# Reordering the per-image gate stage of a fused convolution and Fourier block kernel

### What is the reference?

```python
# layer 0
h = einsum('bchw,oc->bohw', x, pw1_w) + pw1_b
gap = h.mean(axis=(2, 3))
hid = relu(gap @ fc1_w.T + fc1_b)
scores = sigmoid(hid @ fc2_w.T + fc2_b)
idx = top_k(scores, 128)                      # mask: 1.0 at these channels
h = relu(h)
offsets = tanh(h.mean(axis=(2, 3)) @ off_w.T + off_b).reshape(B, 3, 2)
conv_in = (h * mask)[:, :128]
for i, (ksz, base) in enumerate([(3, dw3), (5, dw5), (7, dw7)]):
    scale, shift = sigmoid(offsets[:, i, 0]), tanh(offsets[:, i, 1])
    w = base[:128][None] * (1.0 + scale) + shift
    outs.append(dw_conv(conv_in, w, ksz))     # depthwise
out = einsum('bchw,oc->bohw', concat(outs), pw_w[:, :384]) + pw_b + x
# layer 1, on out
x_proj = einsum('bchw,mc->bmhw', out, w_in)   # 16 maps
f = fftshift(fft2(x_proj))
# histogram of |f| by angle -> two peak angles -> gain map of 0.8, 1.0, 1.2
x_enh = ifft2(ifftshift(f * gain)).real
result = out + einsum('bmhw,cm->bchw', x_enh, w_out)
```

### Which lines change?

The computed values stay the same sums and products, in another order. The offsets come right after the means; the tap tables are made in four pieces (channels 0 to 7, 8 to 41, 42 to 105, 106 to 127), of which the first two in the gate and the last two between the first groups of the convolution. The dense layers run beside the first taps; the ranking and the pointwise weights run at the convolution's end. `columns_back` runs after chunks 26 to 29 of stage A in two PSUM banks, `rows_back` between the steps of the gate. ScalarE makes one of the four pieces of the first `side` copy in the gate and three in stage C. Column vectors are broadcast by the matmul's operand instead of by copies. Cut to its core:

```diff
 XQ = 3 * NCH
-FD, FA = 42, 3
-OFFSETS, ADDED, LOW0, LOW1 = 26, 32, 39, 41
+FD, FA = 40, 3
+MEANS, OFFSETS, GAP, ADD, LOW, HIDDEN, SCORES, RANK = 6, 7, 8, (15, 17, 22, 24), (16, 20, 23, 25), 19, 21, 33
+TAPCH = (0, 8, 42, 106, P)
...
+        tapw = [slice(a * GROUPS, b * GROUPS) for a, b in zip(TAPCH, TAPCH[1:])]
...
+        tap_sum = [yst2[:, tapw[0]], yst2[:, tapw[1]], *free]
...
-                sp.dma_start(tap_sum[1], t["taps"][:, TAPS0:TAPS]).then_inc(taps_in, 16)
+                first = slice(0, tapw[1].stop)
+                sp.dma_start(yst2[:, first], t["taps"][:, first]).then_inc(first_taps_in, 16)
...
-                sp.wait_ge(hb_ready, n * NCH + (NCH + CX))
-                sp.sem_inc(passed["sp"], 1)
-                sp.wait_ge(x_used, n * XQ + (CX + NCH))
-                sp.sem_inc(passed["sp"], 1)
-                sp.dma_start(tap_sum[0], t["taps"][:, 0:TAPS0]).then_inc(taps_in, 16)
-                sp.dma_start(pwT, t["pwT"]).then_inc(taps_in, 16)
+                if onehots:
+                    sp.wait_ge(l_pe, (n - 1) * LP + 15)
+                    sp.sem_inc(passed["sp"], 1)
+                for i in (2, 3):
+                    sp.dma_start(tap_sum[i], t["taps"][:, tapw[i]]).then_inc(taps_in, 16)
...
-                if gated:
-                    sp.wait_ge(fc_dve, n * FD + FD)
-                    sp.sem_inc(passed["sp"], 1)
...
                     if g == 1:
+                        sp.wait_ge(v_ready, n * NV + NV)
+                        sp.sem_inc(passed["sp"], 1)
+                        sp.dma_start(pwT, t["pwT"]).then_inc(pw_in, 16)
+                        sp.wait_ge(fc_dve, n * FD + LOW[3])
+                        sp.sem_inc(passed["sp"], 1)
...
+            def phase_a(n, enhance):
+
+                last = J4 - 2 if enhance else J4 - 1
+                with act.Fori(0, last) as j:
                     for s in range(4):
                         relu_chunk(n, j, s)
                         high_input(n, j + (s + 2) // 4, (s + 2) % 4)
-                for s in range(4):
-                    relu_chunk(n, J4 - 1, s)
-                    if s < 2:
-                        high_input(n, J4 - 1, s + 2)
+                for c in range(last * 4, NCH):
+                    relu_chunk(n, c // 4, c % 4)
+                    if c + 2 < NCH:
+                        high_input(n, (c + 2) // 4, (c + 2) % 4)
+                    if enhance and c >= NCH - 4:
+                        columns_back(n - 1, c - (NCH - 4))
...
-            def phase_b(n):
-
+            def high_table(n, i, at):
+                act.wait_ge(fc_dve, n * FD + ADD[i])
+                S.copy(wtap[:, tapw[i]], tap_sum[i]).then_inc(taps_high, 1)
+
+            def phase_b(n, enhance):
+
+                act.wait_ge(lo_done, n * NCH + (NCH + C2))
+                act.sem_inc(passed["act"], 1)
+                side_piece(0, 0, 0)
+                if enhance:
+                    rows_back(n - 1, 0)
                 act.wait_ge(fc_dve, n * FD + OFFSETS)
                 S.activation(offt[:, :], off[:, :], ACT.Tanh).then_inc(fc_act, 1)
                 act.wait_ge(fc_act, n * FA + 1)
                 S.activation(th[:, 0:3], offt[:, 0:3], ACT.Tanh, scale=0.5).then_inc(fc_act, 1)
                 S.activation(th[:, 3:6], offt[:, 3:6], ACT.Tanh).then_inc(fc_act, 1)
-                act.wait_ge(lo_done, n * NCH + (NCH + C2))
-                act.sem_inc(passed["act"], 1)
-                for w in range(4):
-                    side_piece(0, 0, w)
-                for i in range(2):
-                    act.wait_ge(fc_dve, n * FD + (ADDED + 1 + i))
-                    S.copy(wtap[:, i * TAPS0:TAPS0 + i * (TAPS - TAPS0)], tap_sum[i]).then_inc(taps_high, 1)
+                if enhance:
+                    rows_back(n - 1, 1)
+                    rows_back(n - 1, 2)
+                high_table(n, 0, 1)
+                if enhance:
+                    rows_back(n - 1, 3)
+                high_table(n, 1, 2)
...
+            def conv_block(n, jj, i, more, tables=False):
...
+                    if tables and g % 2:
+                        high_table(n, 2 + g // 2, 3)
                     if more or i == 0:
                         side_piece(jj * 2 + (i + 1), 1 - i, g)
 
             def phase_c(n):
                 high_taps(n, 0, 0)
+                side_piece(0, 0, 1)
                 high_taps(n, 1, 1)
-                with act.Fori(0, J4 // 2 - 1) as jj:
+                side_piece(0, 0, 2)
+                side_piece(0, 0, 3)
+                conv_block(n, 0, 0, True, True)
+                conv_block(n, 0, 1, True)
+                with act.Fori(1, J4 // 2 - 1) as jj:
                     for i in range(2):
                         conv_block(n, jj, i, True)
                 for i in range(2):
...
+            def add_shifts(n, i):
+                if i == 0:
+                    dve.wait_ge(first_taps_in, n * 16 + 16)
+                    dve.sem_inc(passed["dve"], 1)
+                if i == 2:
+                    dve.wait_ge(taps_in, n * 32 + 32)
+                    dve.sem_inc(passed["dve"], 1)
+                part = tap_sum[i].rearrange("p (c g) -> p c g", g=GROUPS)
+                step(V.tensor_tensor(part, part, shifts[:, :].unsqueeze(1).to_broadcast(list(part.shape)), ALU.add))
+                assert steps[0] == ADD[i], (i, steps)
+
+            def low_table(n, i):
+                dve.wait_ge(taps_high, n * 4 + (i + 1))
+                low = wtap[P // 2:P, tapw[i]]
+                step(V.tensor_tensor(low, tap_sum[i][P // 2:P], low, ALU.subtract))
+                assert steps[0] == LOW[i], (i, steps)
+
...
                 dve.wait_ge(xh_done, n * NCH + NCH)
-                fc(V.tensor_reduce(xsum[:, :], xs[:, :, :], AX.X, ALU.add))
-                fc_products(1)
-                fc(V.scalar_tensor_tensor(out=gap[:, :], in0=ps[7][:, 0:KH], scalar=1.0 / PIX, in1=k["b1col"][:],
-                                          op0=ALU.mult, op1=ALU.add))
-                fc_products(2)
...
                 dve.wait_ge(hsum, n + 1)
-                fc(V.tensor_tensor(hdiag, ps[5][:, :].rearrange("p (t c) -> p t c", c=P),
...
                 step(V.tensor_scalar(g2s[:, 0:1], g2[:, 0:1], 1.0 / (PW1_SCALE * PIX), None, ALU.mult))
-                fc(V.tensor_scalar(g2s[:, 1:2], g2[:, 1:2], 1.0 / PIX, None, ALU.mult))
-                for i in range(KH):
-                    fc(V.tensor_scalar(g2b[:, i, :], ones[:, :], g2s[:, i:i + 1], None, ALU.mult))
-                assert steps[0] == 15, steps
...
+                step(V.tensor_scalar(g2s[:, 1:2], g2[:, 1:2], 1.0 / PIX, None, ALU.mult))
+                assert steps[0] == MEANS, steps
+
+                fc_products(n, 2)
+                step(V.tensor_tensor(off[:, :], ps[5][:, 8:14], k["offbB"][:], ALU.add))
                 assert steps[0] == OFFSETS, steps
+                step(V.scalar_tensor_tensor(out=gap[:, :], in0=ps[4][:, 0:KH], scalar=1.0 / PIX, in1=k["b1col"][:],
+                                            op0=ALU.mult, op1=ALU.add))
+                assert steps[0] == GAP, steps
+                if enhance:
+                    rows_back(n - 1, 0)
+
                 dve.wait_ge(fc_act, n * FA + FA)
-                fc(V.tensor_scalar(s1p[:, :], th[:, 0:3], 0.5, 1.5, ALU.mult, ALU.add))
-                fc(V.reciprocal(rs[:, :], s1p[:, :]))
-                fc(V.tensor_tensor(rq[:, :], th[:, 3:6], rs[:, :], ALU.mult))
+                fc(n, V.tensor_scalar(s1p[:, :], th[:, 0:3], 0.5, 1.5, ALU.mult, ALU.add))
+                fc(n, V.reciprocal(rs[:, :], s1p[:, :]))
+                fc(n, V.tensor_tensor(rq[:, :], th[:, 3:6], rs[:, :], ALU.mult))
                 step(V.tensor_copy(R[:, 0], rq[:, :].unsqueeze(1).to_broadcast([P, TY // 2, 3])))
                 step(V.tensor_copy(R[:, 1], rq[:, ::-1].unsqueeze(1).to_broadcast([P, TY // 2, 3])))
                 dve.wait_ge(fc_dve, n * FD + steps[0])
-                fc(V.tensor_tensor(shifts[:, :], R.rearrange("p h r q -> p (h r q)"), k["istap"][:], ALU.mult))
-                assert steps[0] == ADDED, steps
-
-                dve.wait_ge(taps_in, n * 48 + 48)
+                fc(n, V.tensor_tensor(shifts[:, :], R.rearrange("p h r q -> p (h r q)"), k["istap"][:], ALU.mult))
+                add_shifts(n, 0)
+                if enhance:
+                    rows_back(n - 1, 1)
+                low_table(n, 0)
+                add_shifts(n, 1)
+                if enhance:
+                    rows_back(n - 1, 2)
+                    rows_back(n - 1, 3)
+
...
+            def first_tables(n):
+
+                low_taps(n, 0, 0)
+                fc_products(n, 3)
+                fc(n, V.tensor_tensor(hid_raw[:, :], ps[4][:, KH:KH + HID // P], k["fc1b"][:], ALU.add))
+                step(V.tensor_scalar(hid[:, :], hid_raw[:, :], 0.0, None, ALU.max))
+                assert steps[0] == HIDDEN, steps
+                toeplitz(n, 0, 0)
+                low_table(n, 1)
+                fc_products(n, 4)
```

(207 more changed lines are left out.)

50 lines of the change are left out of this document (19 added, 31 removed).

### What did one profiled run look like?

One profiled execution on the slowest core, in us unless ns is written; L12 is line 12 of the kernel. 1 busy time (PEld: TensorE's weight loads), 2 busy tenths in 40 slices (PEclk: granted clock), 3 DMA queues, 4 the chain that ended last, 5 costly groups with the idle time before them and its releaser, 6 DMA issues.

```text
span 4763.8 us, 104735 instructions
## 1 busy us (share of the span) xinstructions
PE 4127.5 (87%) x31008; PEld 2895.1 (61%) x31008; DVE 2859.5 (60%) x5691; ACT 2560.2 (54%) x4265; POOL 1471.2 (31%) x1416
## 2 busy tenths in 40 slices
PE   7789978899788997889978999789997899878973
PEld 4676657666566655666557565665656656566650
DVE  5772479624785257942679427793368823787233
ACT  5674556545565455654656436564466644665520
POOL 1335213351143502344024440334303252123520
PEclk9899989999899998999989999899998999988985
DMA  5369639995499945998569984699747997489948
GB/s 164 118 191 336 232 109 315 321 327 189 136 308 322 329 165 158 317 326 294 168 189 312 324 295 141 212 313 325 268 143 235 308 333 250 128 266 305 337 158 295
DMA packets 869368, 1186.30 MB, mean 249 GB/s; under 512 B 122622, under 2 KB 519343, under 8 KB 869072
## 3 DMA queue, kind: packets, MB, share of 16 engines
q1 hardware_dynamic: 819920, 1144.61, 72.5%
q0 software_dynamic: 49152, 37.87, 3.9%
HBM read 666.27 MB, written 478.15 MB: 240 GB/s over the span
## 4 chain that ended last, share of the span: by engine, by line
PE 55%; DVE 17%; issue 10%; DMA 9%; SPq 4%; ACT 4%; DVEq 1%; ACTq 0%
PE ps L1309 21%; PE ps L1319 9%; DMA conv_out<-work 7%; PE ps L1256 6%; PE ps L1168 5%; DVE work L865 4%; PE ps L1152 3%; DVE yst L890 2%; DVE work L870 2%; ACT side L568 2%; DVE work L716 2%; PE ps L1157 2%; PE ps L1175 2%; PE ps L1164 1%; SPq L320 1%
## 5 line engine op out<-in xcount | busy, mean ns | idle before, releaser
L1256 PE MATMUL ps<-work,arena 128*128 128x384 f16 x3072 | 1067.3, 347 | 119.7 <-DVE work L870 85.7
L922 DVE SCALAR_TENSOR_TENSOR yst<-ps,xr 128x512 f32<-128x512 f32 x512 | 329.9, 686 | 1052.5 <-PE ps L1309 1027.9
L1256 PE MATMUL ps<-work,side 128*128 128x224 f16 x3072 | 824.8, 269 | 91.3 <-ACT side L568 91.3
L471 POOL DMA_DIRECT2D ends<-arena x384 | 209.6, 548 | 2124.1 <-DVE arena L725 1213.6
L1309 PE MATMUL ps<-work,pwh 128*128 128x512 f16 x3072 | 754.6, 382 | 64.8 <-issue 64.8
L595 ACT COPY work<-ps 128x384 f32<-128x384 f32 x1024 | 482.2, 488 | 581.9 <-PE ps L1256 327.8
L1256 PE MATMUL ps<-work,ends 128*128 128x192 f16 x3072 | 780.7, 254 | 0.0
L865 DVE TENSOR_TENSOR work<-work,k_mask 128x2304 f16<-128x2304 f16 x512 | 692.3, 1352 | 4.9 <-PE ps L1256 1.3
L1256 PEld LDWEIGHTS ps<-work,arena 128*128 (+1 forms) x3072 | 445.7, 145 | 244.2 <-issue 216.6
L506 POOL TENSOR_TENSOR work<-work 128x1536 f16<-128x1536 f32 x128 | 396.9, 3100 | 635.3 <-ACT work L620 635.3
L1309 PEld LDWEIGHTS ps<-work,pwh 128*128 128x128 f16 x3072 | 303.6, 104 | 376.6 <-issue 76.3
(11 more groups left out here) (197 smaller groups left out, 6435.2 us busy)
## 6 DMA issues: line engine op xcount, KB each, us to landing
xr<-in_x SPq DMA_DIRECT2D x512, 512.0 KB, 7.3
conv_out<-work SPq DMA_DIRECT2D x1024, 192.0 KB, 4.3
block_out<-yst SPq DMA_DIRECT2D x256, 512.0 KB, 5.9
xr<-block_out SPq DMA_DIRECT2D x256, 512.0 KB, 5.7
out<-yst SPq DMA_DIRECT2D x256, 512.0 KB, 4.4
arena<-conv_out SPq DMA_DIRECT2D x128, 768.0 KB, 8.2
work<-conv_out SPq DMA_DIRECT2D x120, 768.0 KB, 8.0
work<-in_onehot SPq DMA_DIRECT2D x40, 585.0 KB, 4.7
```

The source lines that it names most:

```text
L922: ins = V.scalar_tensor_tensor(out=yst[g][:, h, :], in0=ps[2 * g + h][:, :], scalar=1.0 / (PW1_SCALE * PW_SCALE), in1=xr[s][:, h, :], op0= ...
L1256: return T.matmul(out, lhs, rhs, start=start, stop=stop, skip_group_check=True)
```

### How long did it take before?

| | before |
|---|---|
| median of 3 runs | 4768.18 us (4767.47 to 4768.82) |
| profiled execution | 4765.58 us, span 4763.8 us |
| PE busy | 4127.5 us (87%) |
| DVE busy | 2859.5 us (60%) |
| ACT busy | 2560.2 us (54%) |
| POOL busy | 1471.2 us (31%) |
| granted TensorE clock, mean | 0.934 of full speed |

### What happened to the run time?

About level: a run takes 0.3% more time than it did.

The changed kernel takes 4777.01 us (median of 8 runs, 4774.19 to 4787.08), the kernel before in the same comparison 4765.89 us (8 runs, 4754.59 to 4768.82). The ratio is 1.003, 95% interval 1.0021 to 1.004: slower by 0.3%, where 1.6% faster was forecast.

What follows compares the result with a forecast made beforehand. The prediction took a serial chain in the gate as the bound: 22 - 3 - 7 - 4 = 8 us per image, seven times 56 us, plus about 20 us in the first, together 76 us: 4692 us, range 4635 to 4735.

Steps and rivals of the forecast that it cites:

- The chain of the gate shrinks: Gate: VectorE has the first masked matrices some 16 us after `xsum`, with most table and weight work off that path.
- First full channel: Convolution's start: first full channel at 19 us, behind ScalarE's side copies (6.99 us in series); 22 us saved per gate.
- Products moved into stage A: Stage A: the 32 products of `columns_back`, following each other in 0.22 us, make 7 us where TensorE is busy.
- Bank waits: Stage A: third and fourth groups of `columns_back` wait for ScalarE to empty a bank behind its chunk work, 4 us.
- The later tables: Convolution's first groups: VectorE's adds and differences for the later tables cost about 5 us, 3 of them counted as lost.
- The ranking and the weights at the convolution's end: Convolution's end: ranking and pointwise weights should hide behind the last stores and loads in DRAM; no cost in the sum.
- The first image saves 20 us: First image: it has no inverse transform and saves about 20 us, added to the 56 us of the other seven.
- The way to the other side: Convolution held by DMA waits for what it gained; 11 us in stage A, 3 us late weights stay: 4790 us; slower 0.06.

### Why was the prediction wrong?

The forecast was 4692 us, 8 us less in each image with an inverse transform and 20 us less in the first. The change measured 4777.01 us against 4765.89 us. The main cause of that outcome: the gate stage became 24.6 us shorter as meant, but stage A ahead of it became 15.3 us longer, because the four product groups of the inverse transform (`columns_back`) were moved into the stretch where TensorE is the pacer. With these groups back in the gate, `rows_back` behind them and the rest of the change kept, the kernel took 4697.2 us, 80 us less than the changed one and 1.3% less than the one before. The convolution gave back another 9.5 us an image and the way to the pointwise stage 3.1 us.

Most of stage A's loss was foreseen (11 of 15.3 us). That 8 us won became 3.3 us lost comes from three terms of about the same size: stage A cost 4.3 us more than forecast, gate and convolution together won 15.1 us (24.6 - 9.5) where 19 (22 - 3) were forecast, and the end of the convolution, put at nothing, cost 3.1 us. The first image adds 14 us once: 6 us saved of 20.

Step by step:

- *The chain of the gate shrinks, first masked matrices 16 us after the reduction to `xsum`, the gate's first step.* Right: 16.6 us, where it took 40.8.
- *First full channel (all three of its operands there) 19 us after that reduction, 22 us saved.* Nearly: 21.2 us (678.27 to 699.46) in the second image, 20 us saved. The side copies on ScalarE, 1.8 us each, were rightly named as the last to be ready, but their delay was put 2 us too small.
- *Products moved into stage A cost 7 us.* Right: with the bank waits taken away stage A is 133.0 us, 7.1 more than before.
- *Bank waits cost 4 us.* Wrong by half: 8.2 us an image. The third and fourth product groups wait 2.47 us each for ScalarE to empty a bank, since its copy stands behind a rectified chunk and the next chunk's input in its own list; these 4.9 us are near the forecast. The other 3.3 us were put at nothing: after the idle time the granted clock, 1.00 before it, was 0.51, and the third group's products took 3.44 us instead of 1.8. One bank more took both away and made the kernel 62 us faster (4714.64 us). Even so it stays 17 us slower than with the groups in the gate.
- *The later tables cost 3 us at the convolution's start.* Too small, and the loss was more than the tables: the convolution grew by 9.5 us, of which 4.3 us are the longer wait ahead of its second matmul, counted in the first full channel above, and 5.2 us come behind it. Doing the adds and differences of the later tables on one channel per piece gave 27 us (3.9 us in a convolution); leaving out the three late side copies gave 38 us (5.7 us in a convolution of the profiled execution). A late side copy delays the first channels, these the evacuations, the third group's high taps stand behind those in ScalarE's list, and VectorE, the pacer of the next groups, idles 3.65 us; the convolution is 9.2 us behind after its first eighth and 9.5 at its end, so this loss is not made up later.
- *The ranking and the weights at the convolution's end are hidden.* The arithmetic is: it ends at 912.8 us in the second image, 6 us ahead of the first pointwise matmul at 919.1. The stretch still grew by 3.1 us. The load of the weights' source table, which stands in the queue ahead of the last stores, accounts for half: loaded once at the start it gave 12 us. What makes the other 1.6 us was not tried.
- *The first image saves 20 us.* Wrong: 6 us. Its gate fell by 18.8 us, but its convolution grew by 10.0 us. The sum left out for this image the tables and side copies that it counted for the others.
- *The way to the other side: the convolution is held by DMA and waits for what it gained, while 11 us in stage A and 3 us at the weights stay (4790 us).* Its terms do not give its time: 14 us in seven images on top of 4768 make 4866 us, or 4846 with the first image's 20 us off. That 4777 lies near 4790 is luck. The reason did not hold either: what the third bank took out of stage A, 8.2 us an image, reached the end whole (62 us). Only with the side copies and most of the later table work gone did VectorE wait (2.58 us) behind the stores of the first results at the convolution's start: four edits (a third bank, the weights' table loaded once, no late side copies, shortened tables) that gave 62, 12, 38 and 27 us alone gave 101 us together, 38 less than their sum. The convolution is then 207.6 us, still 4.3 more than before; what of that the stores hold is not shown by a run.

The sum by image: +7.1 and +8.2 in stage A, -24.6 in the gate, +9.5 in the convolution, +3.1 behind it, together +3.3 us, where -8 was forecast.

### What carries over to other kernels?

Work that lies in the shadow of another engine's chain is cheap; before it is moved to where its own engine is the pacer, price it at full length there, and count what it gains where it stood: here four groups of matmuls moved for 5.0 us won in the gate and 14.9 us lost in stage A. When matmul groups are slipped between others, look at what stands ahead of each bank's evacuation in the other engine's list; a wait of 2.47 us in a busy stretch cost about 1.6 us more in clock here. Where several steps are moved out of a serial stretch, follow each engine's list through the first groups behind it: the one that was last to be ready (here a side copy of 1.8 us) sets the start of a pipeline whose pacer cannot catch up.

### What did the runs show of the hardware?

TensorE idle for 2.47 us in a stretch where the granted clock had been 1.00 was followed by 3.5 us at a granted clock of 0.51, and then by 1.00 again; with the idle time removed by a third bank the same products ran in a stretch of 17 us at 1.00 without a break. Waiting 2.47 us thus cost about 1.6 us more in slower products. A second idle time of 2.47 us, one chunk later, was followed by a stretch of 3.05 us at 0.60.
